# Output rows finished one product earlier, a reordered head, and four adapter heads moved into the steps of a fused AdaLN/FFN kernel

## The chip, the cores and the metric

One core of a Trainium2 chip runs the whole program: TensorE (PE), VectorE (DVE), ScalarE (ACT), GpSimd (POOL), SyncE (SP, which here only issues transfers) and 16 DMA engines. The metric is the time of one execution on the device in microseconds (us); lower is better.

## The reference

`x` is 32 batches of 128 tokens of 2048 features. All arithmetic is fp32. Two layers follow each other:

```python
# layer 0: an adapter of rank 16 chosen per batch, then 16 heads of FFN over permuted features
Bx  = einsum('bni,bri->bnr', x, B[ids])          # 8 adapters, rank 16
c   = einsum('bnr,bor->bno', Bx, A[ids])
t   = gelu(einsum('bhd,hdm->bhm', c[:, perm].reshape(-1, 16, 128), up))     # m = 512
x1  = x + einsum('bhm,hmd->bhd', t, down).reshape(-1, 2048)[:, unperm]
# layer 1: a mixer over the 128 tokens of a batch with a session's weights, masks, then a dense layer
h   = gelu(einsum('bct,bch->bht', x1 * cmask, W_sess[sess]) + b_sess[sess]) # 256 hidden
y   = (einsum('bht,hs->bst', h, W2) + b2) * tmask
out = x1 + einsum('bsk,nk->bsn', y, dequantize(qweight)) + bias             # 2048 x 2048
```

## The kernel before

**Precision.** An fp32 operand is split into a high and a low part, and a product is two or three matmuls. The adapter and `up` are folded: for each of the 16 heads, `G[h] = A^T[perm rows] x up[h]` is one product of 128 x 128 by 128 x 512, split into three bf16 parts and stored in DRAM (`g_parts`); the hidden product of a step multiplies rows of it (`gw`) with the parts of `Bx` (`bxw`).

**Stage 0, the head.** `stage0_order` writes out an order that all engines follow: `chunk(0, c)` for four chunks of `Bx` of batch group 0 (line 897; a chunk reads 1 MB of `xT` in two halves of 512 KB, buffer `xch`, two halves deep), and `weights(pair)` for four pairs of heads (`EARLY = 8`: line 881 on TensorE, `prepare` on ScalarE line 1106 and on VectorE lines 1365 to 1369, three stores at line 1109). VectorE first makes all index tables, session biases and the time mask (lines 1317 to 1350 and 1404 to 1408). GpSimd picks each batch's adapter columns of `B` out of `bcol` (`pick_b`, line 669, a copy of 128 x 256 for each batch), stores the parts of `Bx` (`store_bx`, line 452) and gathers the first rows of `x`. ScalarE issues the load of the session weights `wraw` and the store of the time masks, and waits for that store. The engines meet in `enter_stage1` (semaphore `s_ph1`).

**Stage 1, the steps.** 128 steps, step `s` = batch group `s // 4 % 8` with head `4 * (s // 32) + s % 4`; a quarter `q` is 32 steps and four heads. A step on TensorE is: hidden product (line 928), transposes, one chunk of a later group in quarter 0 (groups 1 to 7), the down product of step `s-1` (949), mixer products of steps 6 and 7 back (979, 997). ScalarE does two gelus per half step (lines 1130, 1132), VectorE the low parts (1431) and `x1` (1530). `split_w` (lines 1425, 1427) splits the session weights in step 1, and ScalarE stores them in step 2 (line 1217). Steps 0 and 1 have two chunks each. Heads 8 to 15 (`LATE`) are made in quarter 1, one in every fourth step: one matmul at line 1030 into bank `YP`, a copy by VectorE to `late_g_rest`, then `late_g` on GpSimd (lines 758 to 766: three parts, the store to `g_parts`, the gather of the next rows of `A`). `load_g(h)` on SP waits for that store and reads the head back into `gw` (line 522, four transfers).

GpSimd's queue per batch group, in order: in quarter 0 a `pick_b` three groups ahead; four `scatter_x1` (712, each waits for the `x1` of its step); `gather_x` of the group after next (lines 691, 695: an index copy and four gathers); in quarter 0 `later_bx` two groups ahead (452, waits for that group's last chunk); `gather_w` (700, 704). In group 7 each scatter is followed by `down_parts` (736, 738) for quarter 1. SP's queue is in order too.

**Stage 2, the dense layer.** Four pairs of groups, each of seven products (`PRODUCTS`) of eight slots; a slot is 16 matmuls of 128 x 512 (lines 1072, 1074) into all eight PSUM banks. After the eighth slot of a product the banks are emptied: by ScalarE after products 0, 1 and 3, by VectorE after 2, 4, 5 and 6 (lines 1573, 1576, 1580, 1584). The next product may use a bank only once it is emptied. `final(pr, x, ...)` says which output row is finished in slot `x`; a row is two operations of VectorE on 128 x 512 (1606: times `dense_sb`, plus `zero_part` from ScalarE; 1610: plus `x1r`, loaded by SP at line 628) and a store by GpSimd (854). Before the change, rows of products 3 and 4 are made in slots 24 to 39, those of product 5 in slots 48 to 55 (during product 6), and those of product 6 in slots 0 to 7 of the next pair, or after the last matmul:

```python
if x < 0 and x >= -HK and not first:
    return 32 * pr - 16 + x + HK, 0, 2 * pr - 2, x + HK
if 0 <= x < HK and not first:
    return 32 * pr - 8 + x, 1, 2 * pr - 1, x
```

Of the kernel before, what the change touches and what calls it, by code (L numbers as in the profile page):

```python
# [32 lines left out]
I8 = mybir.dt.int8  # L33
# [21 lines left out]
EARLY = 8  # L55
LATE = H - EARLY
KC = NK // HQ
CREDIT = 1
BXS = 16 * 3
# [27 lines left out]
def chunks_of(i, k):  # L87

    if isinstance(i, int) and i == 0 and k < 2:
        return [(1, 2 * k), (1, 2 * k + 1)]  # L90
    g, c = (2 * i + 1, k + 2) if k < 2 else (2 * i + 2, k - 2) if k < 6 else (2 * i + 3, k - 6)
    return [] if isinstance(i, int) and g >= NG else [(g, c)]
# [6 lines left out]
def step_loop(engine, body, tail):  # L99
# [4 lines left out]
    def late_of(i, k):  # L104
        return 2 * i + (k // HQ - 2 * quarter) if k % HQ == 1 else None

    def first_quarter(i):
        for k in range(UNROLL):
            body(i, k, chunks_of(i, k), None)
# [15 lines left out]
def stage0_order(chunk, adapter, weights, down):  # L125
# [21 lines left out]
def build(nc, xT, adown, bdown, up, down, w_sess, b_sess, w2, b2, qw, dense, perm, perm_row,  # L147
          adapter, session, chan_len, time_len, ident, expand, rows, out):
    with ExitStack() as top:
# [9 lines left out]
        ws_dram = nc.dram_tensor("ws_parts", [NS * C + 1, 2 * HID], F32).ap()  # L159
        y_dram = nc.dram_tensor("y_rows", [NIT, P, HQ, GT], F32).ap()  # L160
# [39 lines left out]
        s_bld = sem("b_loaded")  # L200
        s_bpk = [sem(f"b_picked{n}") for n in range(2)]
# [12 lines left out]
        s_xc = [sem(f"x_chunk_loaded{c}") for c in range(2)]  # L214
# [22 lines left out]
        draw0 = sb(st0, "draw0", [P, HQ, MT * P], F32)  # L237
        w_h = sb(st0, "w_h", [P, NS, HID], F32R)
        up_sb = sb(st0, "up_sb", [P, 2, 2, M], F32)
        w_l = sb(st0, "w_l", [P, NS, HID], F32R)  # L240
        gpart = sb(st0, "gpart", [P, 2, 3, 2, M], BF16)
        arow = sb(st0, "arow", [P, EARLY, P], F32)
        pr_i = sb(st0, "pr_i", [P, HQ * P], I32)
        pr_f = sb(st0, "pr_f", [P, HQ * P], F32)
        made_mask = sb(st0, "made_mask", [P, HQ * P], I8)
        sb(st0, "under_grest", [P, 2 * P + D - 3 * HQ * P], F32)
# [13 lines left out]
        sb(st0, "under_act_l", [P, 6912], F32)  # L260
# [15 lines left out]
        sb(st1, "over_stage1", [P, B], F32)  # L276
# [8 lines left out]
        bcol = sb(stb, "bcol", [P, NK, P], F32)  # L285
        bsel = sb(stb, "b_selected", [P, 2, GB, (NK + 1) * R], F32)
        xch = sb(stb, "xch", [P, 2, KC // 2, GT], F32)
# [4 lines left out]
        draw = sb(stc, "draw", [P, HQ, MT * P], F32)  # L292
        lup = sb(stc, "late_up", [P, 2, M], F32)
        larow = sb(stc, "late_a_rows", [P, 2, P], F32)
        lgrest = sb(stc, "late_g_rest", [P, M], F32)
# [87 lines left out]
        s_os = [sem(f"out_stored{n}") for n in range(4)]  # L383

# [19 lines left out]
        def final(pr, x, first, last):  # L404

            if x < 0 and x >= -HK and not first:
                return 32 * pr - 16 + x + HK, 0, 2 * pr - 2, x + HK
            if 0 <= x < HK and not first:
                return 32 * pr - 8 + x, 1, 2 * pr - 1, x
# [4 lines left out]
            if 32 <= x < 40:  # L414
                return 32 * pr + x - 24, 0, 2 * pr + 1, x - 32
            if 48 <= x < 56:
                return 32 * pr + x - 32, 0, 2 * pr, x - 48
            return None

# [48 lines left out]
        def _(sp):  # L468
# [3 lines left out]
            def load_chunk(g, c):  # L472

                for h in range(2):
# [3 lines left out]
                    wait(sp, s_xcu, 2 * (HQ * g + c) + h - 1)  # L478
                    sp.dma_start(xch[:, h, :, :],
                                 xT[bass.ds(row, KC // 2 * P), :].rearrange("(k p) t -> p k t", p=P)).then_inc(s_xc[h], 16)  # L480
# [12 lines left out]
            load_up(0)  # L493
            load_up(1)
            for c in range(1, HQ):
                load_chunk(0, c)
            load_down(0, draw0)
            for n in range(2, EARLY // 2):
                load_up(n)
# [43 lines left out]
            def iteration(q, j, par):  # L543
# [4 lines left out]
                if q == 0:  # L548
                    first, count = (HQ * (it + 1) + 2, HQ) if it else (HQ + 1, HQ + 1)
                    for n in range(first, min(first + count, HQ * NG)):  # L550
# [1140 lines left out]
```

## Time and profile before

| | |
|---|---|
| three runs: median, lowest, highest | 1965.15, 1964.21, 1966.6 us |
| the profiled execution: its time, its span | 1957.14, 1955.4 us |
| granted TensorE clock, mean over the span | 0.975 of 2.4 GHz |
| busy in the span: PE, DVE, ACT, POOL | 1845.7 (94%), 1466.5 (75%), 1271.9 (65%), 767.1 us (39%) |
| first matmul of a step; first gelu of step 0 | 62.16; 73.51 us |
| first gelu of step 32 (second quarter) | 362.61 us |
| last matmul starts, span ends | 1936.57, 1955.4 us |

Times inside the program count from the first instruction of the profiled execution. A busy share is an average over stages with different limits; an idle time matters only where it lies on the engine that ends last. The profiled execution took 8 us less than the median of the three runs.

### The profile page before, as it was taken

How to read it: one execution, taken by the hardware profiler on the slowest of the kernel's cores; microseconds unless marked ns; L12 is line 12 of the kernel's file. 1: busy time of each engine (PE TensorE's matmuls, PEld its weight loads, DVE VectorE, ACT ScalarE, POOL GpSimd, SP SyncE). 2: the span in 40 equal slices, each digit the busy share in tenths (PEclk: the TensorE clock that was granted, in tenths of full speed). 3: DMA queues.
4: the chain of work that ended last, by engine and by line, in shares of the span. 5: the costliest groups of instructions: out<-in, count | busy, mean ns of one | idle time of the engine just before them, and what ended most of it. 6: DMA issues, size and time to landing. Idle time of an engine off the chain costs nothing.

```text
span 1955.4 us, 37537 instructions
## 1 busy us (share of the span) xinstructions
PE 1845.7 (94%) x10784; PEld 1502.6 (77%) x10785; DVE 1466.5 (75%) x2078; ACT 1271.9 (65%) x1703; POOL 767.1 (39%) x781
## 2 busy tenths in 40 slices
PE   3488999999999999999999899999999999999996
PEld 1266777888887888888888688788888788878885
DVE  3357787888888888888888768985486738773677
ACT  0255667878777788888888455666575657555654
POOL 4156564777777655466455365100010101010001
PEclk8589999999999999999999999999999999999998
DMA  8867787765566656675456597776486746683575
GB/s 266 262 212 252 239 251 224 201 185 179 182 186 202 187 161 184 182 200 161 147 162 188 183 324 244 234 232 215 134 263 189 262 141 212 202 288 114 191 235 194
DMA packets 230216, 404.22 MB, mean 207 GB/s; under 512 B 25729, under 2 KB 101377, under 8 KB 227650
## 3 DMA queue, kind: packets, MB, share of 16 engines
q1 hardware_dynamic: 106160, 206.12, 34.6%
q0 software_dynamic: 48128, 156.05, 24.3%
q10 hardware_dynamic: 75794, 40.47, 7.0%
q8 instruction: 60, 0.98, 0.2%
q14 instruction: 74, 0.61, 0.1%
HBM read 292.58 MB, written 109.92 MB: 206 GB/s over the span
## 4 chain that ended last, share of the span: by engine, by line
PE 62%; DVE 4%; issue 2%; DMA 1%; POOL 1%; ACT 0%; DVEq 0%; ACTq 0%; SPq 0%; POOLq 0%
PE psum L1072 19%; PE psum L1074 19%; PE psum L949 9%; PE psum L979 5%; PE psum L997 4%; PE psum L928 3%; PE psum L960 2%; PE psum L1019 1%; DVE yl L1458 1%; DVE out_rows L1606 1%; DVE part L1593 0%; DMA qraw<-qw,qidx 0%; DVE act_l L1431 0%; DVE qraw L1439 0%; DVE y_sum L1450 0%
## 5 line engine op out<-in xcount | busy, mean ns | idle before, releaser
L1072 PE MATMUL psum<-yh,qf 128*128 128x512 f32 x1792 | 702.4, 392 | 11.3 <-DVE yl L1458 4.4
L1074 PE MATMUL psum<-yl,qf 128*128 128x512 f32 x1792 | 701.0, 391 | 0.0
L1072 PEld LDWEIGHTS psum<-yh,qf 128*128 128x128 f32 x1792 | 338.0, 189 | 88.2 <-DVE dense_t L1584 6.0
L1130 ACT ACTIVATE act_h<-psum 128x1024 fp32r<-128x1024 f32 x256 | 263.7, 1030 | 205.5 <-PE psum L928 202.5
L1074 PEld LDWEIGHTS psum<-yl,qf 128*128 128x128 f32 x1792 | 338.4, 189 | 69.1
L1431 DVE TENSOR_TENSOR act_l<-act_raw,act_h 128x1024 fp32r<-128x1024 f32 x256 | 331.8, 1299 | 61.6 <-ACT act_raw L1132 60.3
L949 PE MATMUL psum<-act_h,dwt 128*128 128x512 f32 x1024 | 339.1, 413 | 4.4 <-issue 2.8
L854 POOL DMA_DIRECT2D out<-out_rows x128 | 69.3, 541 | 667.3 <-DVE out_rows L1610 652.3
L1151 ACT ACTIVATE qf<-qi 128x1024 fp32r<-128x1024 int8 x160 | 171.6, 1073 | 181.1 <-PE psum L1074 150.0
L1132 ACT ACTIVATE act_raw<-psum 128x1024 f32<-128x1024 f32 x256 | 264.5, 1033 | 0.0
L712 POOL DMA_INDIRECT x_rows<-xt,step_x_idx x128 | 143.8, 1124 | 210.8 <-DVE xt L1530 172.6
L949 PEld LDWEIGHTS psum<-act_h,dwt 128*128 128x128 f32 x1024 | 184.1, 191 | 51.5 <-issue 20.8
L949 PE MATMUL psum<-act_l,dwt 128*128 128x512 f32 x512 | 202.8, 396 | 0.0
L1203 ACT ACTIVATE act_raw<-psum,bias_v 128x512 f32<-128x512 f32 x256 | 162.3, 687 | 51.2 <-PE psum L979 48.9
L1458 DVE TENSOR_TENSOR yl<-y_sum,yh 128x512 fp32r<-128x512 f32 x160 | 119.8, 749 | 96.8 <-ACT yh L1168 96.6
L704 POOL DMA_INDIRECT ws<-ws_parts,step_w_idx x128 | 155.3, 1214 | 54.9 <-issue 28.0
L695 POOL DMA_INDIRECT xt<-xT,step_x_idx x128 | 151.4, 1183 | 56.6 <-issue 27.8
L928 PEld LDWEIGHTS psum<-bxw,gw 112*128 x2048 | 120.1, 98 | 56.8 <-issue 53.4
L928 PE MATMUL psum<-bxw,gw 112*128 112x128 bf16 x2048 | 145.5, 222 | 18.2 <-issue 13.4
L1488 DVE TENSOR_TENSOR mixer_l<-act_raw,mixer_h 128x1024 fp32r<-128x1024 f32 x125 | 157.8, 1262 | 4.3
L979 PE MATMUL psum<-x1c_h,ws 128*128 128x512 f32 x512 | 159.3, 392 | 0.3 <-issue 0.3
L1472 DVE SCALAR_TENSOR_TENSOR y_masked<-psum,b_sb,time_mask 128x512 f32<-128x512 f32 x128 | 96.0, 750 | 76.4 <-PE psum L997 59.5
(122 smaller groups left out, 2796.1 us busy)
## 6 DMA issues: line engine op xcount, KB each, us to landing
y_raw_a<-y_rows SPq DMA_DIRECT2D x240, 256.0 KB, 4.4
y_raw_b<-y_rows SPq DMA_DIRECT2D x144, 256.0 KB, 4.4
xch<-xT SPq DMA_DIRECT2D x64, 512.0 KB, 5.2
x1r<-x_rows SPq DMA_DIRECT2D x128, 256.0 KB, 4.7
out<-out_rows POOLq DMA_DIRECT2D x128, 256.0 KB, 4.2
y_rows<-y_turned_even ACTq DMA_DIRECT2D x60, 256.0 KB
y_rows<-y_turned_odd ACTq DMA_DIRECT2D x60, 256.0 KB, 4.2
gw<-g_parts SPq DMA_DIRECT2D x48, 256.0 KB, 6.5
```

What stands on the lines that cost most here:

```text
L704: nc.gpsimd.indirect_dma_start(ws[:, par, b, :, :].rearrange("p x h -> p (x h)").bitcast(F32), None, ws_dram[:], bass.IndirectOffsetOnAxis ...
L928: mm = nc.tensor.matmul(u[:, m, b * C:(b + 1) * C], g_tile, bxw[0:KG, k // HQ, b * C:(b + 1) * C], start=True, stop=True)
L949: mm = nc.tensor.matmul(DN, dwt[:, hq, w, m, :], a[:, dn[1] % 2, m // 2, m % 2, :], start=(m == 0 and n == 0), stop=(m == MT - 1 and n == 2))
L979: mm = nc.tensor.matmul(u[:, x, :], ws[:, par, b, w, x * P:(x + 1) * P], a[:, par, b, :], start=(n == 0), stop=(n == 2))
L1072: nc.tensor.matmul(psum[:, n, :], qf[:, x % QF, n * P:(n + 1) * P], yh[:, x % 4, :], start=first_mm, stop=False, skip_group_check=True)
L1074: mm = nc.tensor.matmul(psum[:, n, :], qf[:, x % QF, n * P:(n + 1) * P], yl[:, x % 4, :], start=False, stop=kk == HK - 1, skip_group_check ...
L1130: nc.scalar.activation(ah[:, k % 2, part, :, :], U[(k + part) % 2], ACT.Gelu)
L1132: nc.scalar.activation(raw[:, part, :, :], U[(k + part) % 2], ACT.Gelu).then_inc(s_gl, 1)
L1151: nc.scalar.activation(qf[:, x % QF, :], qi[:, QHOME[p], kk, :], ACT.Copy).then_inc(s_qf, 1)
L1203: a = nc.scalar.activation(raw[:, mixer_slot(k, now), x, :], U[k % 2][:, x, :], ACT.Gelu, bias=bias_v[:, x, bass.ds(b, 1)])
L1431: v.tensor_tensor(al[:, par, slot, :, :], raw[:, slot, :, :], ah[:, par, slot, :, :].bitcast(F32), ALU.subtract).then_inc(done_sem, 1)
L1488: v.tensor_tensor(rest[:] if now or k % 2 == 0 else rest, raw[:, mixer_slot(k - 1, now or k == 0), :, :], (high[:] if now or k % 2 == 0 el ...
```

## The change

It has four parts. **(1) Rows of products 5 and 6** are prepared one product ahead: in slots 40 to 47 and 48 to 55 the sum so far, `part` or `part2`, becomes `sum * dense + zero_part + x1` in place, and the emptying of the banks after product 5 and 6 is one `scalar_tensor_tensor`, psum times `dense` plus that row, stored straight from `part` or `part2`. **(2) The head**: two pairs of heads instead of four (`EARLY = 4`), four half buffers for `xch`, the chunks (1,0) and (1,1) moved into it from step 0, and a new order. ScalarE turns `bcol` into a table by adapter, stored in DRAM (1 MB) after step 0's gelus; from group 3 on four gathers (`gather_b`) take the place of `pick_b`. **(3)** The load of the session weights, the table's store and the mask's store are issued after the gelus of steps 0 and 1; `split_w` moves from step 1 to 2 and its store from step 2 to 3. **(4) Twelve late heads** instead of eight: four more in steps 26, 27, 29 and 31 (`LATE_STEPS`, `k` of the last pair of groups of quarter 0 -> number of the late head), with their split on GpSimd in groups 6 and 7. In quarter 0, `later_bx` moves ahead of `gather_x`.

```diff
-EARLY = 8
+EARLY = 4
+LATE_STEPS = {2: 0, 3: 1, 5: 2, 7: 3}
+FIRST_LATE = len(LATE_STEPS)
@@ stage0_order @@
     chunk(0, 0)
     weights(0)
-    chunk(0, 1)
-    weights(1)
-    chunk(0, 2)
-    chunk(0, 3)
+    for c in range(1, HQ):
+        chunk(0, c)
     if adapter:
         adapter(0)
-    for pair in range(2, EARLY // 2):
-        weights(pair)
-        if down and pair == 2:
-            down()
+    weights(1)
+    if rest:
+        rest()
+    if down:
+        down()
+    chunk(1, 0)
+    chunk(1, 1)
@@ SP @@
-                    wait(sp, s_xcu, 2 * (HQ * g + c) + h - 1)
+                    wait(sp, s_xcu, 2 * (HQ * g + c) + h - 3)
@@ SP, iteration @@
+                    if it == NG - 2:
+                        sp.wait_ge(s_xcu, 2 * HQ * NG - 2)
+                        load_late_up(0)
+                        load_late_up(1)
@@ SP, after the loads of bx and gw @@
             load_g(0)
-            load_g(1)
             sp.wait_ge(s_bst, BXS)
             load_bx(0, 0, 0, 0)
+            load_chunk(1, 2)
+            load_g(1)
+            load_chunk(1, 3)
             for h in range(2, HQ):
                 load_g(h)
-            load_chunk(1, 0)
@@ SP, end of quarter 0 @@
+                    load_late_up(2)
+                    load_late_up(3)
                     iteration(q, NG // 2 - 1, 1)
-                    load_late_up(0)
-                    load_late_up(1)
+                    load_late_up(4)
+                    load_late_up(5)
@@ GpSimd, iteration @@
-                    if q == 0 and hq == 2 and it + 3 < NG:
-                        pick_b(it + 3, ids)
+                    if q == 0 and hq == 1 and it + 3 < NG:
+                        gather_b(it + 3)
                     if q == 1 and hq == 2:
-                        late_g(it - NG)
+                        late_g(it - NG + FIRST_LATE)
+                    if q == 0 and HQ * it + hq - HQ * (NG - 2) in LATE_STEPS:
+                        late_g(LATE_STEPS[HQ * it + hq - HQ * (NG - 2)])
+                    if q == 0 and hq == HQ - 1 and it == NG - 3:
+                        pool.wait_ge(s_xcu, 2 * HQ * NG - 2)
                         gather_late_a(0)
                         gather_late_a(1)
                     scatter_x1(it, par, hq)
+                if q == 0 and it + 2 < NG:
+                    later_bx(it + 2)
                 ...
                     gather_x(it + 2, par, 2 * it + 4)
-                if q == 0 and it + 2 < NG:
-                    later_bx(it + 2)
@@ ScalarE, head @@
+            act.wait_ge(s_bld, 16)
+            nc.scalar.activation(b_by_a[:], bcol[:].rearrange("p k (r a) -> p a k r", a=NA), ACT.Copy).then_inc(s_bpm, 1)
...
-            act.wait_ge(s_mm, 1)
-            act.dma_start(mask_dram[:, :], made_mask[:]).then_inc(s_mst, 16)
-            act.dma_start(wraw[:], w_sess[:].rearrange("(s c) h -> c s h", c=C)).then_inc(s_wraw, 16)
-            act.wait_ge(s_mst, 16)
@@ VectorE, bank_out @@
                     elif p == 5:
-                        a = v.tensor_tensor(dt_[:, n, :], psum[:, n, :], part[:, n, :], ALU.add)
+                        dve.wait_ge(s_o, 32 * pr + 2 * NB + n + 1)
+                        a = v.scalar_tensor_tensor(part[:, n, :], psum[:, n, :], dense_sb[:, 0, n:n + 1], part[:, n, :],
+                                                   ALU.mult, ALU.add)
                     else:
-                        a = v.tensor_tensor(dt_[:, n, :], psum[:, n, :], part2[:, n, :], ALU.add)
+                        dve.wait_ge(s_o, 32 * pr + 3 * NB + n + 1)
+                        a = v.scalar_tensor_tensor(part2[:, n, :], psum[:, n, :], dense_sb[:, 0, NB + n:NB + n + 1],
+                                                   part2[:, n, :], ALU.mult, ALU.add)
@@ GpSimd, new @@
+            def store_part(pr, which, n):
+                g, half, src = ((2 * pr, 0, part), (2 * pr + 1, 1, part2))[which]
+                pool.wait_ge(s_evd, NB * (4 * pr + 2 + which) + n + 1)
+                pool.dma_start(out[bass.ds(row, P), :], src[:, n, :]).then_inc(s_ops[which], 16)
```

## Rows read from the trace of the kernel before

**Rows 1.** Two stretches: us, busy us (count) of PE, PEld, DVE, ACT, POOL; clock, DMA share, GB/s

```profile
0.00:100.00 100.00, 41.36 (x374) 24.15 (x375) 37.76 (x95) 18.51 (x18) 30.14 (x42) 0.71 0.88 266
100.00:160.00 60.00, 48.35 (x408) 35.82 (x409) 32.21 (x44) 29.98 (x37) 33.32 (x33) 0.86 0.71 216
```

**Rows 2.** Timeline of the head: start us, us, engine line

```profile
62.16 2.19 PE L928 MATMUL psum<-bxw,gw 112*128 112x128 bf16 x16 [13.41 <-issue]
...
71.99 0.19 POOL L691 COPY step_x_idx<-x_idx 128x4 int32<-128x4 int32 x1 [26.29 <-ACTq L1123]
...
73.51 1.02 ACT L1130 ACTIVATE act_h<-psum 128x1024 fp32r<-128x1024 f32 x1
```

**Rows 3.** DMA issues before 62 us: the last number is us to landing

```profile
bx_parts<-bxp POOLq DMA_DIRECT2D x3, 32.0 KB, 9.3
```

**Rows 4.** ScalarE's timeline: first gelu of steps 9, 12, 13 and 34

```profile
164.49 1.03 ACT L1130 ACTIVATE act_h<-psum 128x1024 fp32r<-128x1024 f32 x1 [1.27 <-PE psum L928]
...
190.16 1.02 ACT L1130 ACTIVATE act_h<-psum 128x1024 fp32r<-128x1024 f32 x1 [1.34 <-PE psum L928]
...
200.94 1.03 ACT L1130 ACTIVATE act_h<-psum 128x1024 fp32r<-128x1024 f32 x1 [1.34 <-PE psum L928]
...
378.05 1.03 ACT L1130 ACTIVATE act_h<-psum 128x1024 fp32r<-128x1024 f32 x1 [1.34 <-PE psum L928]
```

**Rows 5.** Waits in step 20 (262 to 273 us): total us, times, longest

```profile
PE psum L897 <- DMA xch<-xT: 1.8, 2, 1.4
```

**Rows 6.** GpSimd's timeline in the last two groups of quarter 0 and in quarter 1

```profile
318.92 2.16 POOL L452 DMA_DIRECT2D bx_parts<-bxp  x3
...
340.37 0.96 POOL L712 DMA_INDIRECT x_rows<-xt,step_x_idx  x1 [7.01 <-DVE xt L1530]
...
349.09 1.15 POOL L691 COPY step_x_idx<-x_idx 128x4 int32<-128x4 int32 x1 [7.76 <-DMA x_rows<-xt,step_x_idx]
...
367.16 1.36 POOL L712 DMA_INDIRECT x_rows<-xt,step_x_idx  x1 [0.30 <-issue]
...
370.67 1.28 POOL L712 DMA_INDIRECT x_rows<-xt,step_x_idx  x1 [0.16 <-issue]
...
429.45 0.62 POOL L758 CAST late_g_parts<-late_g_rest 128x512 bf16<-128x512 f32 x1
...
434.74 0.81 POOL L766 DMA_DIRECT2D g_parts<-late_g_parts  x1 [0.30 <-POOL late_g_parts L764]
...
437.17 0.99 POOL L712 DMA_INDIRECT x_rows<-xt,step_x_idx  x1 [0.30 <-issue]
```

**Rows 7.** Loads of gw (line 522), 325 to 360 us: landing

```profile
DMA to landing us min/median/max: 4.1/7.1/13.2
```

**Rows 8.** The product of a late head (line 1030), two records each

```profile
L1030 PE MATMUL psum<-late_up,late_a_rows x16: 592/594/668, 371.0 to 583.6; 128*128 128x512 f32 x16
```

**Rows 9.** VectorE at the ends of products 4, 5 and 6, pair 0, and 5, pair 2

```profile
1261.69 4.87 DVE L1576 TENSOR_TENSOR part<-psum,part 128x512 f32<-128x512 f32 x8
...
1290.27 4.88 DVE L1580 TENSOR_TENSOR dense_t<-psum,part 128x512 f32<-128x512 f32 x8 [1.69 <-PE psum L1074]
...
1296.86 0.75 DVE L1606 SCALAR_TENSOR_TENSOR out_rows<-dense_t,dense_sb,zero_part 128x512 f32<-128x512 f32 x1
...
1300.06 0.75 DVE L1606 SCALAR_TENSOR_TENSOR out_rows<-dense_t,dense_sb,zero_part 128x512 f32<-128x512 f32 x1
...
1321.12 4.27 DVE L1584 TENSOR_TENSOR dense_t<-psum,part 128x512 f32<-128x512 f32 x7
...
1699.35 4.87 DVE L1580 TENSOR_TENSOR dense_t<-psum,part 128x512 f32<-128x512 f32 x8 [1.84 <-PE psum L1074]
```

**Rows 10.** TensorE in stage 2, idle before line 1072: us, times

```profile
  DVE dense_t L1584: 9.5, 10
```

**Rows 11.** The tail, VectorE

```profile
1935.02 4.88 DVE L1584 TENSOR_TENSOR dense_t<-psum,part 128x512 f32<-128x512 f32 x8 [4.61 <-PE psum L1074]
...
1950.85 0.69 DVE L1610 TENSOR_TENSOR out_rows<-out_rows,x1r 128x512 f32<-128x512 f32 x1
```

**Rows 12.** The tail, GpSimd's last store

```profile
1952.13 0.54 POOL L854 DMA_DIRECT2D out<-out_rows  x1 [0.85 <-DVE out_rows L1610]
```

More of the change, by code:

```diff
@@ L200, in build @@
         s_bld = sem("b_loaded")
+        s_bgt = [sem(f"b_gathered{n}") for n in range(2)]
+        s_bix = sem("b_index_made")
+        s_bpm = sem("b_by_adapter")
+        s_btb = sem("b_table_stored")
         s_bpk = [sem(f"b_picked{n}") for n in range(2)]
@@ L213, in build @@
         s_acol = sem("a_tiles_picked")
-        s_xc = [sem(f"x_chunk_loaded{c}") for c in range(2)]
+        s_xc = [sem(f"x_half_chunk_loaded{n}") for n in range(4)]
         s_xcu = sem("x_chunk_used")
@@ L383, in build @@
         s_os = [sem(f"out_stored{n}") for n in range(4)]
+        s_ops = [sem(f"out_of_part_stored{n}") for n in range(2)]
         def chunk_bank(g, c):
@@ L404, in final @@
         def final(pr, x, first, last):
[L406 to L409, printed above, removed]
+            if x < 0:
+                return None if first else (32 * pr + x, 1, 2 * pr - 1, x + HK)
             if last:
@@ L493, in _ @@
             load_up(0)
+            load_chunk(0, 1)
             load_up(1)
-            for c in range(1, HQ):
-                load_chunk(0, c)
+            load_chunk(0, 2)
+            load_chunk(0, 3)
+            load_chunk(1, 0)
+            load_chunk(1, 1)
             load_down(0, draw0)
-            for n in range(2, EARLY // 2):
-                load_up(n)
             def load_bx(g, par, free, stored):
@@ L675, in gather_a @@
             def gather_a(n):
-                for h in range(n * HQ, (n + 1) * HQ):
+                for h in range(2 * n, 2 * n + 2):
                     nc.gpsimd.indirect_dma_start(
@@ L682, in _ @@
             pool.wait_ge(s_perm, 16)
-            gather_a(0)
+            for n in range(EARLY // 2):
+                gather_a(n)
             pool.wait_ge(s_bid, 32)
@@ L862, in pool_pair @@
                     event = final(pr, t - 1, first, last)
-                    if event:
+                    if event and whole(t - 1):
                         store_out(event)
+                    if t >= 48:
+                        store_part(pr, 0, t - 48)
+                    elif not first and t < 0:
+                        store_part(pr - 1, 0, t + HK)
+                    elif not first and t < HK:
+                        store_part(pr - 1, 1, t)
             pool_pair(0, -4, SLOTS - 4, first=True)
@@ L1507, in step @@
                     if late is not None:
-                        dve.wait_ge(s_lg, late + 1)
-                        wait(dve, s_lgs, late)
-                        v.tensor_copy(lgrest[:], YP).then_inc(s_lge, 1)
-                    if isinstance(i, int) and (i, k) == (0, 1):
+                        e, turn, nth = late
+                        dve.wait_ge(s_lg, e + 1)
+                        wait(dve, s_lgs, e - 1)
+                        v.tensor_copy(lgrest[:, turn, :], YP).then_inc(s_lge, 1)
+                    if isinstance(i, int) and (i, k) == (0, 2):
                         split_w()
@@ L1592, in combine @@
                     dve.wait_ge(s_v, 16 * pr + n + 1)
+                elif not (isinstance(pr, int) and pr == 0):
+                    dve.wait_ge(s_ops[1], 16 * NB * pr)
                 v.tensor_tensor(part2[:, n, :] if p == 3 else part[:, n, :], part[:, n, :], dt_[:, n, :],
@@ L1615, in vector_pair @@
                     ends = kk == HK - 1 and p in DVE_OUT and valid(t, first, last)
-                    if ends and p < PRODUCTS - 1:
+                    if ends and p < 5:
                         bank_out(pr, p)
@@ L1622, in vector_pair @@
                         out_row(pr, t, event)
-                    if ends and p == PRODUCTS - 1:
-                        bank_out(pr - 1, p)
+                    if ends and p >= 5:
+                        bank_out(pr if t >= 0 else pr - 1, p)
                     if first:
```

200 lines of the change are left out of this document (121 added, 79 removed).

## The prediction

> **What bounds the kernel.** I read the busy times first: TensorE is busy 94% of the span, so time can be won only where it stands or runs cold. Then I looked for those places: the head, the first steps, the ends of products and the tail. The windows show the head [rows 1]: in the first 100 us TensorE works 41 us at a clock of 0.71 while the DMA engines are busy 88% of the time; from 100 to 160 us it works 48 of 60 us and DMA is at 71%. The head's timeline shows its last gates [rows 2]: the first hidden product comes at 62.2, GpSimd enters stage 1 at 72.0, released by ScalarE's queue after 26 us, and the first gelu is at 73.5. By the code it is the landing of the mask store that ScalarE waits for. In the steps the rhythm of ScalarE's first gelu is the clock of stage 1 [rows 4]. In stage 2 TensorE hardly stands: 9.5 us before line 1072 are due to the emptying after product 6 [rows 10]. The tail is pure VectorE and GpSimd [rows 11, 12].
>
> **The head, to step 9.** Step 9 begins at 164.5 [rows 4]. Two limits hold at once. The first is the chain of gates. Removed from it: pairs 2 and 3 of heads, the mask's landing and ScalarE's issues. In the new order the four chunks of group 0 are done about 27 us, since the half chunks are no longer loaded after the one before is used; the `Bx` store is then issued at 28 to 31, lands 9.3 us later [rows 3], is read back by 46, and step 0 starts near 48 instead of 73.5: 25 us. The second is bytes. Up to 164.5 the DMA engines worked 0.88 x 100 + 0.71 x 64.5 = 134 us [rows 1]. Before step 9 the change takes out two of four `up` loads (1 MB) and half the `g_parts` stores (1.5 MB), and adds the 1 MB table and two groups of gathered columns (0.5 MB each): about -2 us at 266 GB/s [rows 1]. The 132 us left at a share of 0.96 make 137.5, so step 9 comes 27 us earlier. This is the tighter of the two, since steps 1 to 3 need `gw` of heads 1 to 3, now loaded behind chunks (1,2) and (1,3). I take -27. Bounds: -15, where only TensorE's own start moves (62.2 to 47); -33, where DMA never stands. The moved load and stores of `wraw`, table and mask stay in this sum with their bytes; their issues lie on ScalarE behind its gelus, while TensorE works on the down product. The split of `wraw` one step later has room: its weights are first used in step 6. The Trainium skill (page "DMA: Bandwidth & Descriptors", section "Issuing engines are not separate DMA queues") says that transfers from any engine run and interleave on the same 16 DMA engines, so moving one to another queue saves only issue time; by that rule a moved megabyte still costs its share, which speaks for the second limit. No row here tells it alone.
>
> **Steps 12, 16, 20 and 24.** Step 12 takes 10.8 us (200.9 - 190.2) where a plain one takes 8.5 (steps 9 to 11: 25.7 / 3 = 8.6) [rows 4]; in step 20 TensorE waits 1.8 us in two pieces for `xch` [rows 5], and a `pick_b` on GpSimd overlaps a slow low part. Steps 16, 20 and 24 repeat the pattern: 1.4, 2.4 and 1.5 above a plain one. SP loads the next chunks behind `load_bx`, which waits for the store of `Bx`; this store now goes ahead of `gather_x`, there are two more buffers, and copies become gathers. Together 2.3 + 1.4 + 2.4 + 1.5 = 7.6; I take -7 (bounds -3 to -8).
>
> **The four late heads.** Their products go to steps that TensorE fills: two records of 0.59 us each [rows 8], partly overlapped, 0.9 us taken (0.6 to 1.2): 4 x 0.9 = +3.6. The copies on VectorE, 0.7 us each, hide behind the down product.
>
> What matters more is when these heads come back. Heads 4 to 7 are needed in steps 32 to 35. Follow GpSimd's queue in the old clock. The `Bx` store of group 7 is at 318.9, the first scatter of group 7 at 367.2 [rows 6]. Into this stretch the change puts `gather_x` of group 7 (behind the store now; five instructions of 1.0 to 1.3 us with their gaps, 7 us) and two `late_g`, each 437.2 - 429.5 = 7.7 us [rows 6], and takes out two gathers (3.2). It can use up idle time of 7.0, and all but about 2 of the 7.8 that it waits for a scatter's landing [rows 6]: 367.2 + 7 + 15.4 - 3.2 - 7.0 - 5.9 = 373.5. A scatter with its `down_parts` takes 3.5 [rows 6], so late head 2 begins at 377, its store leaves 5.3 later [rows 6], lands after some 4 more (the shortest landing of a load, [rows 7]) at 386.5; SP needs 1.7 for four loads, and these land in 7.1 [rows 7]: 395. Step 34's hidden product, 1.3 us ahead of its gelu [rows 4], wants it at 376.7 plus the 3.6 of above: a wait of 15. Late head 3 begins 7.7 + 2 x 3.5 later, at 392, and is in `gw` at 410; step 35 would want it at 380.3 + 15 + 7.6 = 403: 7 more. Together +22. Bounds: 0, if GpSimd arrives without a backlog (then head 2 is back at 376); +40, if each landing takes the 13.2 of the slowest load [rows 7] and TensorE restarts cold. While TensorE waits, `gather_x` and `gather_w` for groups 8 and 9 catch up, so I count nothing for them. SP reaches `load_g(4)` only after `load_late_up(5)`, which waits for step 31's product: step 32 begins up to 6 us late, but this is part of the 15.
>
> **Rows of products 5 and 6.** The number of row operations stays; they move, and 16 emptying operations a pair change form. A plain one takes 4.88 / 8 = 0.61 us in a row, the new form 0.68 by its own duration of 0.75 less the same overlap [rows 9]: 0.5 us for eight banks. At the end of product 5 VectorE now waits on PSUM after eight more rows. In pair 0 the emptying starts at 1290.3 after an idle 1.7, in pair 2 at 1699.35 after 1.8 [rows 9]: both just as the banks are done. In pair 0 a slot with a row takes 1300.06 - 1296.86 = 3.2 us [rows 9]; the emptying of product 4, from 1261.7 for 4.8, and the last row of that product (2.0) end at 1268.5, and 1.8 + 7 x 3.2 + 1.4 later it is 1294.1: 3.8 late, and with 0.22 more per bank TensorE stands 4.5. In the other pairs a slot takes 2.7, the row work of 21.5 fits into the 29 us of a product, and only 0.6 is lost each, three times. After product 6 the emptying was 1.8 late already (1321.1 in pair 0, [rows 9, 10]); it stays so, 0.5 more three times. Sum 4.5 + 1.8 + 1.5 = +8 (bounds +2 to +20, the upper one if the loop's turn and the loads of `x1r` make VectorE 3 us late in every pair). Product 0's slots become light, which gives nothing, since TensorE did not wait there.
>
> **The tail.** Before: emptying from 1935.0, sixteen row operations, last one at 1951.5, last store issued at 1952.1, end at 1955.4, that is 3.3 after the issue [rows 11, 12]. After: eight operations of 0.68 from 1935.0 end at 1940.5; GpSimd follows at 0.7 to 0.85 a store and issues the last at 1941.1 to 1942.3; end at 1944.4 to 1945.6. I take -10.4 (bounds -8, if 2 MB in 6 us are limited by DMA, to -11).
>
> **Sum.** -27 - 7 + 3.6 + 22 + 8 - 10.4 = -10.8. The profiled execution took 1957.1; I subtract the same from the median of the runs, 1965.15, which is 0.4% above it: **1954**.
>
> **The rivals.** *Nothing waits for the late heads* (steps 34, 35). For it: in the old trace GpSimd stands 14.8 us in that stretch. Against: 15.4 + 7 us are added. Time: 1954 - 22 = 1932. *The head is bound by bytes alone*: step 9 comes only as much earlier as DMA stood in the first 100 us, 12 us less the first 2.5, plus the 2 of the bytes saved. For it: its share is 88% there; against: after 100 us it is 71% and prefetch could fill that. Gain 12 instead of 27: 1969. The skill's rule named above would give this if it held alone. *VectorE is the bound in stage 2*: 20 instead of 8: 1966. *Slower*: the wait for late heads at steps 34 and 35 becomes longer than 37 us, from where it outweighs the rest by 0.2%; that needs landings of 13 us [rows 7] for the store and the loads of both heads. At +42 it gives 1974.
>
> **How the numbers follow.** Under 0.2% (3.9 us) this kernel's runs can't tell from no change. My forecast 0.48 (of it 0.04 within 0.2%), no wait 0.22, bytes 0.12, VectorE 0.08, slower 0.10. The range of the forecast alone is 1944 to 1964. The range 1934 to 1970 leaves out the best of the second case and the slower one. Faster 0.44 + 0.22 + 0.02 = 0.68; same 0.04 + 0.10 + 0.03 = 0.17; slower 0.15.
>
> **What would show it.** The first gelu of step 0 near 48 and of step 9 near 137; steps 12 to 25 even at 8.5; TensorE idle at steps 34 and 35 with `gw` as releaser, some 20 us, GpSimd without idle time from group 6 on; VectorE's emptying after product 5 about 4 us late in pair 0 alone; 9 to 10 us from the last matmul to the end. I am wrong if step 9 moves by less than 15, if heads 6 and 7 are back in time, or if TensorE stands at every end of product 5.

## The result

| | before | after |
|---|---|---|
| median of the runs, us | 1964.68 (4 runs, 1960.44 to 1966.6) | 1941.39 (4 runs, 1938.49 to 1944.38) |
| ratio, 95% interval | 1 | 0.9884 [0.9862, 0.9907] |
| profiled execution, us | 1957.14 | 1941.28 |
| first gelu of step 0 / 9 / 25 / 41 / 127 | 73.5 / 164.5 / 309.1 / 430.8 / 1069.5 | 51.7 / 141.9 / 279.6 / 420.5 / 1057.7 |
| from there to the end of the span | 885.9 | 881.9 |

The change gains 23.3 us where the sum had 10.8. The direction held, and the time lies in the stated range of 1934 to 1970, but below the 1944 to 1964 of the forecast case alone: the gain is more than twice the forecast. The pair of profiles shows 15.8 of it; the missing 7 are a subject of their own below.

First the head. These are the windows of the kernel after, with the columns of [rows 1]: length, busy time of PE, PEld, DVE, ACT and POOL, clock, DMA share, GB/s.

```profile
0.00:60.00 60.00, 18.03 (x236) 9.73 (x241) 23.00 (x74) 14.24 (x10) 22.91 (x34) 0.78 0.98 289
60.00:100.00 40.00, 22.28 (x197) 15.94 (x198) 13.71 (x18) 10.55 (x12) 10.02 (x9) 0.69 0.93 257
100.00:142.00 42.00, 40.31 (x375) 30.85 (x374) 28.88 (x41) 27.41 (x36) 26.71 (x27) 1.00 0.88 301
```

The DMA engines work 58.8 + 37.2 + 37.0 = 133.0 us up to step 9, where the sum had 132, at a share of 0.94. The gates in the kernel after's timeline, against [rows 2]:

```profile
28.44 2.17 POOL L472 DMA_DIRECT2D bx_parts<-bxp  x3 [13.80 <-DVE bxp L1474]
...
37.73 2.12 SPq L529 DMA_DIRECT2D bxw<-bx_parts  x3
...
50.49 1.53 PE L986 MATMUL psum<-bxw,gw 112*128 112x128 bf16 x11 [13.99 <-DMA bxw<-bx_parts]
51.69 1.02 ACT L1189 ACTIVATE act_h<-psum 128x1024 fp32r<-128x1024 f32 x1 [7.31 <-PE psum L986]
...
65.03 2.29 PE L986 MATMUL psum<-bxw,gw 112*128 112x128 bf16 x16 [4.03 <-DMA gw<-g_parts]
...
141.95 1.03 ACT L1189 ACTIVATE act_h<-psum 128x1024 fp32r<-128x1024 f32 x1 [1.27 <-issue]
```

TensorE's waits from 50 to 142 us (total us, times, longest):

```profile
PE psum L957 <- DMA xch<-xT: 16.3, 6, 3.7
PE psum L986 <- DMA bxw<-bx_parts: 14.9, 2, 14.0
PE psum L986 <- DMA gw<-g_parts: 4.0, 1, 4.0
```

14.0 us of them lie before step 0; in the steps behind it TensorE still waits 21 us for loads.

Then the late heads. TensorE's waits of the kernel after from 280 to 400 us, and its timeline at these two places:

```profile
PE psum L986 <- DMA gw<-g_parts: 6.9, 1, 6.9
PE psum L1088 <- DMA late_a_rows<-adown,perm_sb: 5.0, 1, 5.0
```

```profile
317.97 2.04 PE L1088 MATMUL psum<-late_up,late_a_rows 128*128 128x512 f32 x2 [5.04 <-DMA late_a_rows<-adown,perm_sb]
...
349.72 2.26 PE L986 MATMUL psum<-bxw,gw 112*128 112x128 bf16 x16 [6.88 <-DMA gw<-g_parts]
```

The first stand is in step 29, at the product of late head 2; the second is step 32's hidden product, which wants head 4. Behind each the granted clock is low: 0.52 from 317 to 323 us and again from 349 to 355. The steps of this stretch took (first gelu to first gelu, ScalarE's timeline) 16.3 us for step 29 and 15.8 for step 31. Steps 34 and 35, where the forecast had its wait, took 7.4 and 7.3. Who is late shows in GpSimd's and SP's rows:

```profile
288.60 2.30 POOL L472 DMA_DIRECT2D bx_parts<-bxp  x3 [8.32 <-DVE bxp L1474]
...
307.50 0.73 POOL L798 CAST late_g_parts<-late_g_rest 128x512 bf16<-128x512 f32 x1
...
314.54 1.64 POOL L789 DMA_INDIRECT late_a_rows<-adown,perm_sb  x1 [0.31 <-issue]
...
348.43 0.82 POOL L806 DMA_DIRECT2D g_parts<-late_g_parts  x1 [0.30 <-POOL late_g_parts L804]
...
361.92 0.81 POOL L806 DMA_DIRECT2D g_parts<-late_g_parts  x1 [0.30 <-POOL late_g_parts L804]
```

```profile
320.05 17.68 SPq L549 DMA_DIRECT2D late_up<-up  x2
337.83 28.88 SPq L543 DMA_DIRECT2D gw<-g_parts  x16
```

GpSimd stands 8.3 us before the store of group 7's `Bx`, and then works to 370 us with no pause above 1.9 us; the gather for late head 2 stands behind the split of late head 0, five instructions in 7.0 us. On SP the loads of `gw` stand behind a load of `up` that waits for step 31's product. Last the tail, which answers to [rows 11, 12]:

```profile
1928.60 5.36 DVE L1663 SCALAR_TENSOR_TENSOR part<-psum,dense_sb,part 128x512 f32<-128x512 f32 x8 [3.57 <-PE psum L1134]
...
1929.94 5.15 POOL L905 DMA_DIRECT2D out<-part  x8 [21.16 <-DVE part L1663]
```

Eight emptyings and eight stores, and the span ends at 1939.6, 4.5 us after the last issue.

### The profile page after: what moved, and what is told of

Its sections match the earlier page's. It is cut to its first block, busy times and chain, and to the rows that moved or that the text cites. A ratio compares the mean times of both kernels' runs of the same rounds, so it can differ in the third digit from the quotient of the medians.

```text
span 1939.6 us, 37472 instructions
## 1 busy us (share of the span) xinstructions
PE 1840.3 (95%) x10784; PEld 1500.3 (77%) x10785; DVE 1458.5 (75%) x2074; ACT 1273.6 (66%) x1702; POOL 796.3 (41%) x801
## 4 chain that ended last, share of the span: by engine, by line
PE 59%; DVE 4%; issue 3%; POOL 2%; DMA 1%; ACT 1%; DVEq 0%; SPq 0%; ACTq 0%; POOLq 0%
PE psum L1132 18%; PE psum L1134 18%; PE psum L1007 8%; PE psum L1037 4%; PE psum L1055 4%; PE psum L986 3%; PE psum L1018 1%; PE psum L1077 1%; DVE yl L1537 1%; DMA y_rows<-y_turned_even 1%; DVE out_rows L1694 0%; DVE y_sum L1529 0%; DMA qraw<-qw,qidx 0%; DVE part L1675 0%; DVE qraw L1518 0%
## 5 line engine op out<-in xcount | busy, mean ns | idle before, releaser
L1189 ACT ACTIVATE act_h<-psum 128x1024 fp32r<-128x1024 f32 x256 | 263.7, 1030 | 219.5 <-PE psum L986 201.0
L1510 DVE TENSOR_TENSOR act_l<-act_raw,act_h 128x1024 fp32r<-128x1024 f32 x256 | 325.9, 1275 | 64.0 <-ACT act_raw L1191 63.0
L896 POOL DMA_DIRECT2D out<-out_rows x64 | 34.7, 542 | 456.4 <-DVE out_rows L1698 456.4
```

The lines of the kernel that those rows point to most:

```text
L1189: nc.scalar.activation(ah[:, k % 2, part, :, :], U[(k + part) % 2], ACT.Gelu)
L1510: v.tensor_tensor(al[:, par, slot, :, :], raw[:, slot, :, :], ah[:, par, slot, :, :].bitcast(F32), ALU.subtract).then_inc(done_sem, 1)
```

## The experiments

Ratios are to the kernel before, with 95% intervals; a difference in us is that of two ratios times the old kernel's 1963 us, unless medians are named. A ratio is not quite the quotient of the medians: for e9, e11 and e12 the medians of their session give gains of 7.6, 17.0 and 38.8 us, the ratios 11, 20 and 42.

**The old kernel again.**

> The kernel before, unchanged, a second profile and more runs. My sum was made against a profiled execution of 1957.1 us, and the kernel's other runs took 1960.4 to 1966.6. Theory 1: the profiled execution was quick by chance or because it was profiled, and the change gained more than 16 us outside it; then this profile lies near 1957 again or near 1964, and its head shows where the 7 us go (first gelu of step 9 later than 164.5). Theory 2: the 7 us lie in stage 2, in waits for loads; then step 9 is at 164.5 again and the ends of the products differ.

Ratio 1.0006 [0.9988, 1.0024]; twelve runs from 1955.6 to 1971.0, median 1964.4. The profiled one took 1956.8, with step 9 at 163.2. Three profiles of the old order (this, before, e10) give step 9 at 163.2 to 166.4, steps 9 to 25 in 144.6 to 147.2, the last step to the end in 885.1 to 887.4. None of the three shows where the runs' other 7 us go. Three profiles further down have the old head and stage 1 too (e9, e14, e15). Over all six, step 9 lies at 163.2 to 169.7, step 41 at 430.7 to 441.7 (mean 435.2) and step 127 at 1067.7 to 1078.7 (mean 1072.1). So one profile is good to some 6 us at step 9, 11 at step 41 and, from step 127 to the end, 2 to 5. The profile of before was the quickest of the six to step 41 and still 2.6 us ahead of the mean at step 127: a part of the 7 us may lie there. In e1 the seven runs above 1963 us had a mean granted clock of 0.970 to 0.975, the five below it 0.975 to 0.977; whether the lost time is waits or low clock stays open.

**Each of the two new waits taken away.**

```diff
                 pool.wait_ge(s_lge, e + 1)
+                if e + 2 < LATE:
+                    gather_late_a(e + 2)
                 wait(pool, s_lgst, 16 * e)
...
-                if e + 2 < LATE:
-                    gather_late_a(e + 2)
```

> The kernel after, but GpSimd issues the gather of the next late head's A rows ahead of splitting the present one (one call moved by seven instructions). In the profile of after TensorE waits 5.0 us for these rows in step 29 and is slowed after it, and the step takes 16.3 us from gelu to gelu where the old kernel took 7.2. Theory A (this wait is a cost of its own): the gather is out 6 to 7 us earlier, step 29 takes about 8, and the time falls by 7 to 9 us, to 1932 to 1935. Rival (it only hides the next wait, for gw at step 32): the time falls by less than 2 us and the wait at step 32 grows by as much.

```diff
                         load_g(q * HQ + hq)
+                        if q == 1 and hq < 2:
+                            load_late_up(4 + hq)
...
-                    load_late_up(4)
-                    load_late_up(5)
```

> The kernel after, but on SP's queue the load of gw for head 4 goes ahead of the loads of up for late heads 4 and 5, the second of which waits for the product in step 31. In the profile of after TensorE waits 6.9 us for gw at step 32, and steps 31 and 32 together take 25 us instead of 14.4. Theory B (the order on SP makes this wait, not the store of the late head): the load leaves near 320 instead of 338, no wait at step 32, and the time falls by 8 to 10 us, to 1931 to 1933. Rival (my forecast: heads 6 and 7 are not back in time): the wait moves to steps 34 and 35 and the time falls by 0 to 3 us.

> Both moves together. Theories A and B: minus 15 to 19 us against the kernel after, 1922 to 1926, steps 26 to 36 take 7.2 to 8.2 each. The forecast's mechanism: late heads 2 and 3 are split on GpSimd at 343 to 370 in the profile of after; if these are what bounds, a wait for gw of heads 6 and 7 at steps 34 and 35 takes the place, and the gain is at most 8.

Ratios 0.9920 [0.9901, 0.9938], 0.9900 [0.9879, 0.9922], 0.9925 [0.9900, 0.9950]: none is faster than the kernel after (0.9884 [0.9862, 0.9907]), e2 and e4 are 7 to 8 us slower, with intervals that just touch. Theories A and B fall. The waits did go from their places, and came back later. TensorE's timeline of e4:

```profile
350.67 2.04 PE L1088 MATMUL psum<-late_up,late_a_rows 128*128 128x512 f32 x2 [6.54 <-DMA late_a_rows<-adown,perm_sb]
363.20 2.28 PE L986 MATMUL psum<-bxw,gw 112*128 112x128 bf16 x16 [3.22 <-DMA gw<-g_parts]
377.45 2.33 PE L986 MATMUL psum<-bxw,gw 112*128 112x128 bf16 x16 [4.93 <-DMA gw<-g_parts]
```

Step 32 began at 335.6 instead of 351.0, and step 36 at 388.6 instead of 383.1. The second and third rows are heads 6 and 7, steps 34 and 35: the forecast's wait. In the kernel after it was hidden behind two earlier ones. In this profile it came to more: three stands of 14.7 us in all instead of two of 11.9, each with a slow start.

One profile carries only so far here. e13 and e16 below have the stage 1 of the kernel after, unchanged. Their steps 25 to 41 took 141.5 and 146.0 us, those of the kernel after 141.0. e16 stands a third time, at step 35 for head 7, where the kernel after did not (its waits from 280 to 400 us):

```profile
PE psum L986 <- DMA gw<-g_parts: 8.5, 2, 6.5
PE psum L1088 <- DMA late_a_rows<-adown,perm_sb: 5.0, 1, 5.0
```

So the forecast's wait for head 7 also comes in some executions of the unchanged order, and e4's 147.5 us in one profile are not clear of the spread; what says that the moves gain nothing is the runs.

**GpSimd's idle time ahead of the stretch.**

```diff
-                if q == 0 and it + 2 < NG:
-                    later_bx(it + 2)
...
                     gather_x(it + 2, par, 2 * it + 4)
+                if q == 0 and it + 2 < NG:
+                    later_bx(it + 2)
```

> The kernel after, but on GpSimd the store of the next group's Bx stands behind gather_x again, in every group, as in the old kernel. It prices the move of that store. Forecast's step (the move makes steps 12 to 24 even, minus 7 us): TensorE waits for xch again in steps 12, 16, 20 and 24, step 25 comes 3 to 7 us later than in the kernel after. Theory G (GpSimd's queue from group 7 on sets when late heads come back, and in the kernel after it stands 8.3 us in step 26 waiting for the Bx of group 7 with gather_x and gather_w behind that wait): this part gives back some 6 us at steps 29 to 36. In all within 4 us of the kernel after. Rival (more buffers alone make the steps even): no later step 25, and 5 to 7 us faster.

> The kernel after, but only the store of group 7's Bx, the last, stands behind gather_x and ahead of gather_w. Theory G: GpSimd has the 8.3 us of idle time in step 26 back, the splits of late heads 0 to 3 end 5 to 7 us earlier, TensorE's wait in step 29 (5.0) goes; but the wait at step 32 is set by SP's order and stays: 5 to 9 us faster, 1932 to 1936. Theory that SP's order and GpSimd's order are independent of this idle time: no change.

> The two moves of e4 (A rows gathered ahead of the split, gw loaded ahead of up) and the last store of Bx behind gather_x. In e4 the two waits of steps 29 and 32 went and came back in steps 33 and 34, so that nothing was gained. Theory G (GpSimd's work between group 7 and group 8 is the bound, and any relief shows one to one): steps 33 and 34 wait 5 to 7 us less than in e4, step 36 near 382, time 1936 to 1940. Rival (the landing of stores and loads is the bound): under 2 us less than e4.

e5: 0.9935 [0.9911, 0.9959], 10 us slower than after. Two things in its profile: steps 9 to 25 took 140.1 instead of 137.6 (144.6 in the old kernel), so of the 7 us won there some 4.5 would belong to buffers and gathers and 2.5 to the moved store. But six other profiles with the store moved in every group (e2, e3, e4, e11, e13, e16) take 137.6 to 139.6 there, so the 2.5 is not clear of the spread. And step 8 waited, which the forecast had nowhere; step 9 came at 147.5, against 140.3 to 142.9 in those profiles without extra bytes:

```profile
136.14 2.37 PE L988 MATMUL psum<-bxw,gw 112*128 112x128 bf16 x16 [6.38 <-DMA bxw<-bx_parts]
```

e6: 0.9893 [0.9868, 0.9917]; e7: 0.9885 [0.9858, 0.9911]: as the kernel after, not the 5 to 9 us that theory G gave e6. In e6 the wait for the A rows went and one of 7.6 us for head 7 came. e7's steps 25 to 41 took 144.2 against e4's 147.5: 3 us where theory G wanted 5 to 7. Most of the 8.3 idle us did not come back.

**Less work on GpSimd, and a better order.**

```diff
-                        v.tensor_copy(lgrest[:, turn, :], YP).then_inc(s_lge, 1)
+                        v.tensor_copy(lgparts[turn][:, 0, :], YP).then_inc(s_lgh, 1)
+                        dve.wait_ge(s_lgh, e + 1)
+                        v.tensor_tensor(lgrest[:, turn, :], YP, lgparts[turn][:, 0, :], ALU.subtract).then_inc(s_lge, 1)
```

> e7, and the first two of the four operations that split a late head go from GpSimd to VectorE, straight from PSUM, with two buffers for the parts. GpSimd has 0.7 + 1.2 us less for each head, 8 us for the four, VectorE some 0.7 us more each. Theory G: another 5 to 8 us faster than e7, step 36 near 376, time 1929 to 1935. Rival (VectorE, which then waits for the landing of an earlier store in the midst of its steps, holds TensorE instead): as e7 or slower, with waits on VectorE in steps 29 to 31.

```diff
+LATE_TURNS = {2: 0, 3: 1, 5: 3}
...
                         down_parts(quad + 1, hq)
+                if q == 0 and it == NG - 2:
+                    late_g(2)
```

> e8, and on GpSimd the split of late head 2 goes ahead of gather_x and gather_w of groups 8 and 7, into 4.9 us in which it stands, and that of late head 3 two places earlier. In e8 TensorE still waits 0.6 and 3.8 us for gw in steps 34 and 35, which with the slow restart cost some 9 us. Theory G (what bounds is when GpSimd comes to the splits): head 2 stored near 324 instead of 345, head 3 near 352; no wait at step 34, 0 to 3 at step 35, and 5 to 8 us faster than e8: 1921 to 1924. Rival (GpSimd's total work, not its order: gather_w of group 7 becomes late and the mixer waits): as e8.

e8: 0.9823 [0.9799, 0.9848], median 1928.8. Two operations a head fewer on GpSimd are 12 us less than e7. e8 also has a second buffer for the parts, so that no split waits for the landing of the store before it; in e7's trace that wait is 1.4 us in all. e12: 0.9785 [0.9768, 0.9802], median 1921.8, 42 us faster than before by its ratio and the best kernel of the study. TensorE's waits of e12 from 280 to 400 us, and GpSimd's stores of heads 6 and 7:

```profile
PE psum L1009 <- issue: 0.6, 1, 0.6
PE psum L1079 <- DVE xt L1614: 0.3, 1, 0.3
```

```profile
321.84 0.81 POOL L806 DMA_DIRECT2D g_parts<-late_g_parts  x1 [0.30 <-DMA x_rows<-xt,step_x_idx]
...
344.85 0.80 POOL L806 DMA_DIRECT2D g_parts<-late_g_parts  x1 [0.30 <-DVE xt L1614]
```

Head 6's parts leave 26.6 us earlier than in the kernel after, head 7's 17.1, and nothing waits for them. Steps 25 to 41 take 125.7 us, the old kernel's 121.6 and 4.1 more: at most 1.0 for each of the four late products. So the waits had cost 140.9 - 125.7 = 15 us in the profile of the kernel after, 20 in that of e16, and the runs of e12 are 19 us below those of the kernel after. Theory G holds for what is done and when on GpSimd, not for its idle time.

**The head.**

```diff
-            act.wait_ge(s_mst, 16)
             act.sem_inc(s_ph1, 1)
...
+        made_mask = mask[:, 1, 0, :]
```

> The kernel before, but ScalarE no longer waits for the landing of the mask's store at the end of stage 0 (the mask is made in the second buffer of time_mask, and its landing is awaited in steps 3 and 6). In the old profile this wait holds ScalarE until 72.0 and the first gelu until 73.5, while the first hidden product is there from 64.4. Theory of gates: the first gelu near 65 and step 9 earlier by 7 to 9 us. Theory of bytes (the loads that the following steps need set their times, whatever the gate): the first gelu near 65, but step 9 earlier by under 3 us and the time within 3 us of before.

```diff
+            for n in range(2):
+                sp.dma_start(more_dram[n], xT[bass.ds(n * HQ * P, HQ * P), :]).then_inc(s_more[n], 16)
```

> The kernel after, and 2 MB of the input copied within DRAM (two copies of 1 MB) ahead of the loads of group 1's later chunks; nothing waits for them until the end. In the profile of after the DMA engines are busy 133 us of the first 142. Theory of bytes: 2 MB at 286 GB/s are 7 us, more if read and write both take an engine's time; step 9 comes 6 to 12 us later and the time rises by as much. Theory of gates (the chain Bx store, its load, first product): step 9 moves under 3 us.

e10: 0.9999 [0.9987, 1.0011]. The first gelu came 7 us earlier and step 1 only at 86.1, since TensorE still has to wait for chunks (21.6 us up to step 9, 7.0 of them at once; 20.3 and at most 4.8 in the kernel before); step 9 at 166.4, no earlier. Two ScalarE rows of e10, and its first wait for a chunk:

```profile
66.37 1.02 ACT L1130 ACTIVATE act_h<-psum 128x1024 fp32r<-128x1024 f32 x1
...
86.08 1.02 ACT L1130 ACTIVATE act_h<-psum 128x1024 fp32r<-128x1024 f32 x1 [15.94 <-PE psum L929]
```

```profile
73.84 1.08 PE L898 MATMUL psum<-xch,b_selected 128*32 128x128 f32 x16 [7.02 <-DMA xch<-xT]
```

The gate that ends last in the profile was worth nothing alone. e11: step 9 at 148.1, 6.2 us later, as bytes would have it; in the runs 0.9897 [0.9879, 0.9915], some 3 us above after by the ratios, 6 by the medians, and within the intervals. But the copies stand on SP's queue ahead of the load of `bxw` as well: the first gelu itself came at 59.0 instead of 51.7, so e11 does not part bytes from gates. What speaks for the loads is e10, in the old kernel, and in the new one the 21 us that TensorE waits for them behind step 0. How much of 2 MB reaches the end stays open, between nothing and some 8 us.

**The rows of stage 2.** e9 puts the stage-2 part of the diff (`final`, `bank_out`, `combine`, `out_row`, `store_part`, `pool_pair`, `vector_pair` and ScalarE's waits) into the kernel before, e13 takes it out of the kernel after; its core:

```diff
-                        a = v.tensor_tensor(dt_[:, n, :], psum[:, n, :], part2[:, n, :], ALU.add)
+                        a = v.scalar_tensor_tensor(part2[:, n, :], psum[:, n, :], dense_sb[:, 0, NB + n:NB + n + 1],
+                                                   part2[:, n, :], ALU.mult, ALU.add)
```

> The kernel before with only the stage-2 part of the change: rows prepared a product ahead, products 5 and 6 emptied with the scale and the addition in one operation and stored from there. The pair of profiles says that after stage 1 the change loses 5.4 us in the products (3.1 of them at the end of product 5 of pair 0) and wins 9.4 at the end, minus 4 in all. Theory 1 (the parts add up, and the 7 us by which the old kernel's other runs are above its profiled one belong to its head and first steps): minus 4 +- 2 against before in the median too. Theory 2 (the 7 us lie in stage 2, where the old rows meet late loads): minus 8 to minus 12.

> The kernel after with only the stage-2 part undone: rows and emptying as in the old kernel. Theory of the profiles (the part is worth 6 us): 1947 to 1949, ratio to before 0.9915. Theory of e9's runs (11 us, more than the profiles show): 1951 to 1954, ratio 0.994. Rival (what e9 gained hung on the old head and first steps): within 3 us of after, ratio 0.989 to 0.990.

e9: 0.9944 [0.9927, 0.9961], 11 us against before. e13: 0.9942 [0.9921, 0.9962], 11 us less gained than after. From both sides the part is worth 11 us in the runs, give or take 3 to 6, and the rest of the change 12. Four profiles with the old rows take 885.1 to 887.5 from the last step to the end (mean 886.5), eleven with the new 877.2 to 881.9 (mean 880.3): 6 us. TensorE's first to last matmul of stage 2 took 829.6 to 832.0 (mean 830.9) with the old rows and 831.4 to 835.8 (mean 834.2) with the new; from the last matmul's start to the end it is 17.7 to 17.8 and 8.0 to 8.4.

```diff
-NP = NG // 2
+NP = 2
...
-                sp.wait_ge(s_os[n], 16 * NG * NK // 4)
+                sp.wait_ge(s_os[n], 16 * 2 * NP * NK // 4)
```

> The kernel before with two of the four pairs of stage 2 (the last two are left out, with half of the output). A pair of the loop takes 205 us of the old profile, so some 1550 us. It is the base for the next two.

> The kernel of e9 (old kernel, only the rows changed) with two of the four pairs. If the gain of 11 us arises at the end (the tail, 10 us by the profiles), it is 9 to 12 here too. If some 5 of it arise in the pairs of the steady loop, it is 6 to 8 here.

> The kernel after with two of the four pairs. The gain against the two-pair kernel before: 23 if nothing of it arises in the last two pairs; 19 to 21 if a part of the gain arises in each pair of the loop.

Medians 1555.8, 1548.5 and 1535.6; ratios 0.7933 [0.7914, 0.7951], 0.7906 [0.7880, 0.7932] and 0.7813 [0.7793, 0.7834]. With two pairs the rows gain 7.2 us by the medians and 5.3 by the ratios, the whole change 20.2 and 23.6; the pair of profiles of e14 and e15 differs by 9.0. By the medians 3 to 4 us of the gain would arise in the last two pairs, by the ratios half of the rows' gain and nothing of the whole change's. The intervals are 4 to 5 us to either side, so none of this is shown. Nor does the spread decide: the runs of e14 lie within 4.5 us and those of e1 within 15.4, but e15, with two pairs and the new rows, has one run 14 us above its median. The end of the two-pair kernels differs besides: 24.7 us (old rows) and 13.2 (new) from the last matmul to the end. The runs gain more by the rows than the profiles show, 11 us against 6 (7.6 by e9's medians); no profile caught where the old rows lose it, and it stays open.

## Why the prediction was wrong

**The head, to step 9: -27 forecast, -22.6 measured** (-24.1 in the means of six old profiles and of three new ones: after, e13, e16). The working held: 133.0 us of DMA work against 132. The share was 0.94 against 0.96, which is 4 us; step 0 began at 51.7, forecast 48. The step called the bytes (27) the tighter limit, though its gates gave 25, and both came out some 4 us short, so the size does not tell them apart. That the loads bind, not the last gate, e10 shows for the old head; for the new one the waits for loads behind step 0 speak for it. The Trainium skill (page "DMA: Bandwidth & Descriptors", section "Issuing engines are not separate DMA queues") says that DMAs run on the same 16 engines and interleave, whichever engine started them. The sum counted the moved transfers in full, and the 133.0 us of DMA work agree with that; no run here moves a transfer from one queue to another and nothing else.

**Steps 12 to 24: -7 forecast, -7.0 measured** (144.6 to 137.6 from step 9 to 25; -9.1 in the means). The steps came out even, 8.5 to 9.3. How it divides over the parts named is not shown; e5 adds that the moved store also covers step 8.

**Late products: +3.6 forecast, +4.1 measured** (e12; 0.9 of it are waits of TensorE).

**The wait for late heads: +22 forecast at steps 34 and 35, 15 measured, at the product of late head 2 in step 29 and at step 32's hidden product** (20 in e16's profile, 19 by e12's runs, so that the size was nearly right). The mechanism was right, GpSimd comes too late to the splits: e4 has the wait at steps 34 and 35, where the forecast had it, e6 and e16 at step 35. The place failed because the step followed one chain only. The gather of the A rows for late head 2 stands behind the split of head 0 in the same backlog, and was not followed; SP's `load_g(4)` behind `load_late_up(5)` was seen and folded into "part of the 15", though it ended last. Each stand gave GpSimd time to catch up, so that the later wait was paid already. The rival without a wait fell.

**Rows of products 5 and 6: +8 forecast, +5.5 in the pair of profiles, +3.3 in the means of all.** This is the step that failed most. In pair 0 products 5 and 6 took 32.4 and 30.5 us, before 30.7 and 29.0, together 3.2 more (forecast 4.5 + 0.5; another 1.5 went at the start of stage 2). These are VectorE's emptying and TensorE's next product there, in the kernel after:

```profile
1283.48 5.36 DVE L1659 SCALAR_TENSOR_TENSOR part<-psum,dense_sb,part 128x512 f32<-128x512 f32 x8
```

```profile
1284.37 0.47 PE L1132 MATMUL psum<-yh,qf 128*128 128x512 f32 x1 [1.45 <-DVE part L1659]
```

The emptying began 31.5 us after the product's start where it was 27.8 before: 3.7 late, as the forecast had it (3.8). But TensorE stood only 1.45 us. In the kernel before, TensorE came to the first bank at 1293.2, 2.3 us after that bank was empty. The forecast left this slack out and counted the lateness in full. Behind the stand TensorE went at the pace of the emptying, 5.1 us for the first slot instead of 3.6, 0.2 us more a bank, as the forecast had it. In the loop's pairs the forecast added 0.6 and 0.5 each; measured are 205.8, 206.0 and 204.6 us a pair against 205.7, 205.2 and 204.6, 0.9 in all instead of 2.8, and 0.3 in the means of four old and eleven new profiles. In the runs the part with the tail is worth 11 us, forecast 2.4; so with the tail at its measured 9.4 the rows are worth about -2 there (+2 by e9's medians), and not +8. The sum priced only what the new rows add and put at nothing what the old ones cost. That they cost something is inferred from the runs; by which wait or clock stays open.

**The tail: -10.4 forecast, -9.4 measured** (17.7 us from the last matmul's start, which is at 1937.8 in the kernel before and not at 1936.57, to 8.3). Eight emptyings took 5.36 where the step had 5.4, the last store was issued at about 1935.1, and the end came 4.5 us later, where 3.3 was taken from a single last store.

**The base.** The sum was made against a profiled execution 7 us quicker than the median, and carried over unchanged. The terms miss by +4.4 (head), -6.3 (late heads, product and wait), -1.7 (steps 41 to 127, priced at nothing) and, by the runs, -8.6 (rows and tail), -12.2 in all: nearly the miss of 12.6. That the single terms add up so well is in part luck, since three are of one pair of profiles and one of the runs; over the means of six old and three new profiles the same stretches miss by +2.9 (head), -2.1 (steps 9 to 25), -5.4 and -0.1, -4.7 in all where the pair has -3.6. Of the rivals, the head bound by bytes alone (gain 12), VectorE as the bound of stage 2 (+20) and the longer wait (+42) are excluded by these rows.

## What to carry to other kernels

When a queue is the bottleneck, the waits that end last are only where its lateness is first seen: taking one away moves it down the queue, and each new stand costs a slow restart besides. Count the work on that queue and the due time of each piece, and move work off it or order it by due time (e8, e12), before touching the waits. A gate that ends last in the head is worth nothing if the loads behind it set the steps. An engine that comes late costs only what is left after the slack of the one that waits for it, so look up when the waiting engine really arrives. And a profile is one draw: a base 8 us from the runs' median, where the forecast gain is 10.8, is a term of the sum.

## What was not expected of the hardware

In the kernel after, a stand of 5.0 us made step 29 8.2 us longer than in e12, and one of 6.9 us made steps 31 and 32 together 9.8 longer: 3 us on top of each stand, with a granted clock of 0.52, near the lower of the two levels (1.2 of 2.4 GHz), in the 6 us behind it. GpSimd issues an indirect transfer in 0.9 to 1.8 us with 0.3 between two; 28 of them, four splits and the other work made it busy 64 of the 82 us from 288 to 370, while the profile's page shows it busy 41% of the span.
